# Deformable loop: z products ahead of ScalarE's spreads in one bracket

## The edit

In the bracket between the second apply of step n and the first apply of step n + 1, the z products are issued ahead of ScalarE's two spreads. They came between ScalarE's spreads and VectorE's. The other bracket stays as it was. ScalarE's, VectorE's and GpSimd's programs are not touched.

```
--- before.py
+++ after.py
@@ -1911,8 +1911,8 @@
                         if first_due(n):
                             make_first(place(n)[2] + 1)
                     if n + 2 < ST:
+                        make_z(n + 2, 0)
                         fill_scalar(n + 2, 0)
-                        make_z(n + 2, 0)
                         fill_vector(n + 2, 0)
```

## The computation

```
ix = wb + off                                   # sampling place of each pixel and of each of 9 taps
x0 = floor(ix); wx1 = ix - x0; wx0 = 1 - wx1
s  = img[x0] * wx0 + img[x0 + 1] * wx1          # zero outside of the image
out = einsum('bchwk,ock->bohw', s, weight)      # over the channels c and the taps k
```

## The kernel as it stood

| what | value |
|---|---|
| time, median of 3 runs | 3923.86 us (3920.85 to 3925.81) |
| the profiled execution, its own time | 3925.22 us |
| its span | 3923.6 us |
| granted TensorE clock, mean | 0.932 |
| PE busy | 3494.0 us (89%) |
| DVE busy | 2640.7 us (67%) |
| ACT busy | 2254.3 us (57%) |
| POOL busy | 1868.6 us (48%) |
| ScalarE's rise (L1728), x1024, mean 1025 ns | 1049.5 us, 578.9 us of idle time before |
| ScalarE's read of z (L1734), x1024, mean 646 ns | 661.6 us, 0.8 us of idle time before |
| VectorE's pairs (L1748), x1024, mean 1219 ns | 1248.0 us, 127.3 us of idle time before |

### Its profile

How to read it: one execution, slowest core, us unless ns; L and a number is a source line. 1 busy time by engine, 2 the same in 40 slices (tenths; PEclk the granted TensorE clock), 3 DMA queues, 4 the chain that set the end, 5 groups by cost and what they waited for, 6 DMA issues and landing times. The chain is left out here.

```text
span 3923.6 us, 149057 instructions
## 1 busy us (share of the span) xinstructions
PE 3494.0 (89%) x64783; PEld 2171.2 (55%) x64783; DVE 2640.7 (67%) x4232; ACT 2254.3 (57%) x2886; POOL 1868.6 (48%) x1744
## 2 busy tenths in 40 slices
PE   6865449699999883999999999999999999999789
PEld 5754426333333310667677677676776776766523
DVE  4513656535444376788888888888888888887765
ACT  4620105344344452677777777777777777777533
POOL 0131234434344133556556566566565655664544
PEclk9966669899999866999999999999999999999899
DMA  5555679665765585222232132222321312221376
GB/s 115 123 113 136 191 163 215 165 218 183 207 229 194 205 335 170 52 75 60 52 80 60 45 89 53 74 60 59 79 60 39 89 50 70 65 61 51 132 233 183
DMA packets 389647, 474.13 MB, mean 121 GB/s; under 512 B 50264, under 2 KB 316248, under 8 KB 375548
## 3 DMA queue, kind: packets, MB, share of 16 engines
q1 hardware_dynamic: 370208, 436.57, 39.6%
q0 software_dynamic: 7296, 23.08, 2.1%
q10 hardware_dynamic: 11528, 5.35, 0.7%
HBM read 266.96 MB, written 197.92 MB: 118 GB/s over the span
## 5 line engine op out<-in xcount | busy, mean ns | idle before, releaser
L1674 POOL TENSOR_SCALAR df_t<-df_t 128x1024 f32<-128x1024 f32 x1024 | 1065.3, 1041 | 860.3 <-ACT df_t L1728 860.1
L1728 ACT ACTIVATE df_t<-df_a 128x1024 f32<-128x1024 f32 x1024 | 1049.5, 1025 | 578.9 <-PE df_a L1819 578.9
L1748 DVE TENSOR_SCALAR df_t<-df_d 128x1024 f32<-128x1024 f32 x1024 | 1248.0, 1219 | 127.3 <-PE df_d L1819 124.4
L1871 PE MATMUL df_o<-df_t,df_zs 128*32 128x128 f32 x36864 | 1222.6, 276 | 1.6 <-issue 0.8
L1871 PEld LDWEIGHTS df_o<-df_t,df_zs 128*32 128x32 f32 x36864 | 946.4, 110 | 337.6 <-issue 237.8
L1852 PE MATMUL df_z<-df_wz,df_x 32*128 32x288 f32 x4096 | 775.3, 454 | 0.3 <-ACT df_zs L1734 0.3
L1734 ACT ACTIVATE df_zs<-df_z 128x576 f32<-128x576 f32 x1024 | 661.6, 646 | 0.8 <-PE df_z L1852 0.8
L1754 DVE TENSOR_SCALAR df_t<-df_s 128x512 f32<-128x512 f32 x512 | 354.3, 692 | 264.2 <-PE df_s L1819 263.9
L1819 PE MATMUL df_d<-df_ix,net_sel 7*128 7x512 bf16 (+1 forms) x2048 | 489.3, 380 | 0.7 <-issue 0.7
L1819 PE MATMUL df_a<-df_ix,net_sel 7*128 7x512 bf16 (+1 forms) x2048 | 398.5, 386 | 19.4 <-DMA df_e<-edge 19.0
L1852 PEld LDWEIGHTS df_z<-df_wz,df_x 32*128 32x128 f32 x4096 | 307.6, 183 | 3.8 <-ACT df_zs L1734 1.2
(11 more groups left out here) (258 smaller groups left out, 5024.3 us busy)
## 6 DMA issues: line engine op xcount, KB each, us to landing
fw_x<-in_x SPq DMA_DIRECT2D x32, 512.0 KB, 7.1
iv_x<-in_x SPq DMA_DIRECT2D x64, 256.0 KB, 4.6
x<-iv_x POOLq DMA_DIRECT2D x64, 256.0 KB, 4.9
gc_x<-x SPq DMA_DIRECT2D x64, 256.0 KB, 8.1
y<-gc_o SPq DMA_DIRECT2D x32, 512.0 KB, 4.3
md_y<-y SPq DMA_DIRECT2D x16, 1024.0 KB, 6.9
md_x<-x SPq DMA_DIRECT2D x64, 256.0 KB, 9.3
x<-md_x SPq DMA_DIRECT2D x8, 2048.0 KB, 15.2
```

Of the source, the lines that this page charges most:

```text
L1674: g.tensor_scalar(t, t, 1.0, 0.0, ALU.min, ALU.max).then_inc(clipped, 1)
L1728: act.activation(t, ps_a[:], ACT.Relu).then_inc(a_read, 1)
L1748: v.tensor_scalar(t, ps_d[:], 0.0, 1.0, ALU.max, ALU.min).then_inc(d_read, 1)
L1871: mm = pe.matmul(ps_o[32 * q:32 * q + 32, 0:P], Zs[:, n % 2, q, 32 * k:32 * k + 32], T[:, n % 2, slot(k), P * q:P * q + P], start=(start a ...
```

## Measured

Slower: a run takes 4.3% more time than it did.

The changed kernel takes 4091.52 us (4087.03 to 4094.16, 4 runs) against 3922.36 us before: slower by 168 to 169 us, a ratio of 1.0429, 95% interval 1.0411 to 1.0447. The forecast was 3937 us with a range up to 3990 us.

What follows compares the result with a forecast made beforehand. VectorE was taken to pace the loop at 4.07 us a turn. Spreads 0.1 to 0.25 us later, less 0.07 us slack, cost 15 to 92 us over 512 turns: forecast 3937 us, 8 in 10 between 3915 and 3990.

Steps and rivals of the forecast that it cites:

- The chain: Deformable loop: later spreads shift ScalarE's pair, its release of the other bracket's z products and the second apply equally.
- about 0.07 us of slack: Loop turn: the z chain takes 4.00 us between brackets' spreads, VectorE's pace 4.07 us, so small delays are mostly absorbed.
- the size of the delay: Changed bracket: ScalarE's spreads come 0.1 to 0.25 us later behind z, whose four matmuls occupy other row groups.
- the prediction's own sum: Loop: delay minus 0.07 us slack, times 512 turns; 0.03 us a turn gives 15 us, 0.18 gives 92 us.
- z's wait for ScalarE's read: Changed bracket: the spreads also fall behind z's own wait for ScalarE; included in the delay without a separate size.
- Nothing gets shorter in exchange: Loop: ScalarE reads z after its rise in either order, so earlier z helps nobody; VectorE's spreads stay behind both.
- The route to a faster kernel: First apply starts sooner where VectorE isn't last; 0.03 us in all turns gives 3908 us; faster by over 0.2%: 0.17.

## Looking back

### Why the prediction was wrong

The loop's turn has two applies, each followed by a bracket of other matmuls: spreads, which ScalarE (its rise) and VectorE read, and z products, which ScalarE reads after its rise. The change put the z products ahead of ScalarE's spreads in one of the two brackets.

The main cause: a spread that is issued behind the z products is reported as done only once they are done, although its record starts with theirs and ends 0.35 us earlier. ScalarE's rise therefore starts 0.83 us after the spreads and not 0.43, its read of z ends 0.4 us later, and the z products of the other bracket and the second apply wait for that read. Between 1600 and 3680 us of the trace, 465 of the 466 rises that wait for spreads start 0.82 or 0.83 us after them in the changed kernel; in the kernel before all 1004 start 0.42 to 0.44 us after them. With TensorE's order untouched, and only ScalarE's rise made to wait for the z products as well, the kernel took 4107 us against 3926; the change took 4092.

Point by point:

- The chain was right, and with it the direction. It was forecast that the later spreads would go through ScalarE's pair to the other bracket's z products and to the second apply, with about 0.07 us of slack. After the change the z products there wait 0.43 us for ScalarE's read of z, 213.5 us in all, where this wait made 1.2 us in all before.
- The step that failed is the size of the delay, put at 0.1 to 0.25 us "since the four z matmuls take 0.75 us in all but occupy other row groups". Other row groups let the spreads run beside z, but not report ahead of it. From bracket start to rise it was 0.43 us (2402.53 to 2402.96) and became 0.84 us (2501.66 to 2502.50): a delay of 0.41 us. Put into the prediction's own sum this gives (0.41 - 0.07) x 512 = 174 us; 168 were measured, 165 of them in the loop. With z cut from 288 to 144 columns in the changed kernel the rise came 0.60 us after the start, and the kernel took 3978 us; the same cut in the kernel before took off only 11 us. The trace of the kernel before had the effect in it: in 17 turns VectorE's spreads were issued behind the z products and began ahead of z's second passes, and VectorE started 0.54 to 0.63 us after them, where in most turns it was 0.43 or 0.44.
- That z's wait for ScalarE's read, now ahead of the spreads, costs little was right: with this wait alone moved ahead the kernel took 3924.1 us, ratio 0.9998 (0.9983 to 1.0014). The prediction gave it no price of its own.
- "Nothing gets shorter in exchange" was nearly so. In the turns compared, the bracket got shorter, from 0.79 us (2402.53 to 2403.32) to 0.68 us (2501.66 to 2502.34). VectorE's copy of the output, which sets the first apply's start in the kernel before and ends 0.18 us ahead of it, now ends 0.26 us ahead of it; the profile still names the copy, and that it is no longer last is argued from these times. But this is a waiting time that moved, not a gain: the other bracket, from its spreads to its z products, went from 0.03 to 0.53 us.
- The route to a faster kernel, z's second passes ending sooner, found nothing: they start 0.34 us after the first passes in the changed kernel (2501.66 to 2502.00), and as much after them in a turn of the kernel before where nothing waits (2411.19 to 2411.53).

The Trainium skill, "TensorE: Matmul & The Clock Gate", Part 3, The mechanism, says that matmuls end in program order, also across row groups, so that the last one issued is the last to finish. The traces here agree for what other engines see: ScalarE starts 0.08 to 0.09 us after the end of z's second passes in both kernels whose spreads are issued behind z, with 288 and with 144 columns, and 0.09 to 0.10 us after it where it was made to wait for z itself. The same place says that they start in program order too; the records here differ: in the other bracket of the kernel before, VectorE's single spread is issued before the z products and is recorded at 2404.78, they at 2404.58.

What stays open: whether the spreads' values lie in PSUM early and only the signal comes late, or whether they are also written late. The first apply needs the row groups of the spreads, and starts 0.34 us after z's second passes begin (2502.00 to 2502.34), just as it does with the spreads issued first and ScalarE made to wait for z (2501.31 to 2501.65). This speaks for the first; it is argued from the records, whose ends are modelled, and no run here isolates it. For the time it makes no difference.

### What to carry to other kernels

Order the matmuls of a bracket by who has to start first on them: one that releases the longest chain goes ahead, even where another would run beside it on other rows of the array, because here what was issued behind was seen as done only at the end of what was ahead. Read the delay of a consumer from its own start (0.43 against 0.83 us here), not from the end of the producer's record. And look at how close the chains of a loop lie: here they were 0.07 us apart, so a delay of 0.41 us on the shorter one cost nearly its full size in each turn. Before trusting that two streams of matmuls are independent, search the trace at hand for the few turns in which they already meet.

### What the hardware showed unexpectedly

Matmul records that overlap (0.01 to 0.02 us between starts; z 0.75 us long in all with 288 columns, spreads 0.39) were seen as done by the other engines only in the order of issue: ScalarE started on the spreads 0.83 us after their start behind 288-column z products, 0.58 us behind 144-column ones, and 0.43 us with the spreads issued first. And a page can name the wrong releaser: where ScalarE was made to wait for the z products, with the spreads issued first, the idle time is still put down to the spreads, 725.6 of 781.4 us.
